# Making both parts of a split on VectorE: the high part of 28 of 46 PSUM evacuations moves from ScalarE to VectorE

**Profile.** One profiled execution on the slowest core, in us unless ns is written; L12 is line 12 of the kernel. 1 busy time (PEld: TensorE's weight loads), 2 busy tenths in 40 slices (PEclk: granted clock), 3 DMA queues, 4 the chain that ended last, 5 costly groups with the idle time before them and its releaser, 6 DMA issues.

```text
span 777.8 us, 14444 instructions
## 1 busy us (share of the span) xinstructions
PE 669.9 (86%) x4918; PEld 394.2 (51%) x4918; DVE 525.2 (68%) x1787; ACT 440.1 (57%) x652; POOL 274.4 (35%) x438
## 2 busy tenths in 40 slices
PE   6688977786885789999999999998989998999957
PEld 5554543342342355655565655655565556565423
DVE  4487577974664655777677676777777777677746
ACT  4024644444333456767566765767676767676534
POOL 5813530256556303233323423223324322433401
PEclk9856787977666679999899989999999999999969
DMA  7754570123411345535171534435353526310371
GB/s 164 200 111 127 160 191 5 42 82 111 120 45 45 104 150 149 159 86 170 35 196 45 136 119 124 121 94 170 95 157 94 170 79 196 88 45 22 99 190 55
DMA packets 95569, 88.45 MB, mean 114 GB/s; under 512 B 8560, under 2 KB 82984, under 8 KB 95496
## 3 DMA queue, kind: packets, MB, share of 16 engines
q1 hardware_dynamic: 90600, 77.21, 36.1%
q0 software_dynamic: 4544, 9.35, 3.6%
q10 hardware_dynamic: 352, 0.97, 0.5%
HBM read 49.79 MB, written 21.32 MB: 91 GB/s over the span
## 4 chain that ended last, share of the span: by engine, by line
PE 65%; DVE 16%; issue 6%; ACT 5%; SPq 2%; DMA 2%; another core or an unknown queue 1%; ACTq 1%; POOL 1%; DVEq 0%
PE ov L912 18%; PE aux L875 15%; PE aux L973 10%; DVE junk L1112 7%; PE aux L925 4%; PE sc L895 3%; PE sc L829 3%; PE aux L930 2%; DVE maxes L1110 2%; ACT probs L780 2%; PE sc L830 2%; PE sc L831 2%; PE aux L953 1%; SPq L619 1%
## 5 line engine op out<-in xcount | busy, mean ns | idle before, releaser
L780 ACT ACTIVATE probs<-sc 128x1024 f32<-128x1024 f32 (+1 forms) x320 | 286.7, 941 | 206.9 <-PE sc L895 163.3
L875 PE MATMUL aux<-kT,qT 32*128 32x512 f32 (+3 forms) x768 | 202.5, 450 | 59.5 <-issue 17.6
L1112 DVE CUSTOM_DVE_ANT_0 junk<-aux,cst 128x512 bf16<-128x512 f32 (+3 forms) x512 | 219.8, 487 | 47.9 <-PE aux L875 38.5
L696 POOL TENSOR_SCALAR_AFFINE_SELECT probs<-probs 128x256 f32<-128x256 f32 x224 | 89.1, 411 | 305.2 <-ACT probs L780 299.6
L1110 DVE TENSOR_REDUCE maxes<-aux 128x1 f32<-128x512 f32 x256 | 163.4, 684 | 28.9 <-PE aux L875 20.9
L912 PE MATMUL ov<-probs,v 128*32 128x512 f32 (+3 forms) x1536 | 179.3, 558 | 0.8 <-POOL probs L696 0.5
L875 PEld LDWEIGHTS aux<-kT,qT 32*128 32x128 f32 x768 | 92.3, 200 | 143.6 <-issue 39.7
L895 PE MATMUL sc<-qT,kT 32*128 32x512 f32 (+3 forms) x768 | 142.7, 437 | 13.9 <-DMA qT<-mT 11.8
L711 POOL DMA_INDIRECT ys<-ysb,back x78 | 75.8, 972 | 102.3 <-DVE ysb L1160 56.5
L973 PEld LDWEIGHTS aux<-w2all,hid 128*128 128x128 f32 x624 | 78.7, 197 | 41.3 <-DVE maxes L1110 24.3
L973 PE MATMUL aux<-w2all,hid 128*128 128x128 f32 x624 | 91.2, 290 | 0.3 <-DVE kql L1049 0.2
(11 more groups left out here) (121 smaller groups left out, 589.4 us busy)
## 6 DMA issues: line engine op xcount, KB each, us to landing
w1b<-w_scr SPq DMA_DIRECT2D x39, 512.0 KB, 5.0
w2all<-in_L_ffn_W SPq DMA_DIRECT2D x39, 256.0 KB
xs<-ysb SPq DMA_DIRECT2D x13, 387.0 KB, 5.5
kT<-kqh SPq DMA_DIRECT2D x32, 128.0 KB
w_scr<-w1b SPq DMA_DIRECT2D x8, 512.0 KB, 3.3
qT<-kqh SPq DMA_DIRECT2D x30, 128.0 KB
xrow<-in_L_attn_x SPq DMA_DIRECT2D x7, 512.0 KB, 6.3
xsin<-xs SPq DMA_DIRECT2D x6, 516.0 KB
```

Source lines behind the costliest of these rows:

```text
L696: last_ = nc.gpsimd.affine_select(out=block_, in_=block_, compare_op=ALU.is_ge, fill=0.0, base=0, pattern=[[0, 2], [1, P]], channel_multip ...
L780: nc.scalar.activation(probs[:, s % 2, 2 * half:2 * half + 2, 0:cols], pair(part)[:, :, 0:cols], ACT.Exp).then_inc(sc_done, 1)
L875: last_ = nc.tensor.matmul(bank(part)[:, at:at + cols], qT[n % 3][rows, P * i:P * i + P], kT[n % 3][rows, k0:k0 + cols], start=True, stop= ...
L1112: last_ = nc.vector.tensor_tensor_reduce(out=junk[:, AUXI[part] % 3, at:at + cols], in0=src, in1=cmask[:, W - cols:W], scale=1.0, scalar=L ...
```

**Starting point.**

- time, median of 3 runs: 778.21 us (777.21 to 779.81)
- the profiled execution: 780.66 us, span 777.8 us, granted clock 0.884
- TensorE busy: 669.9 us (86%)
- VectorE busy: 525.2 us (68%), 1787 instructions
- ScalarE busy: 440.1 us (57%), 652 instructions
- GpSimd busy: 274.4 us (35%)
- chain that ended last: TensorE 65%, VectorE 16%, issue 6%, ScalarE 5%

**Computes.**

```python
x = L0_attn_x                                   # (4, 1024, 128) float32
xn = layernorm(x)
# attention: 16 heads of 8, causal
q, k, v = split(xn @ w_qkv)
att = softmax(where(causal, q @ k.T * 8 ** -0.5, -inf)) @ v @ w_proj + b_proj
# experts: 8 of them, hidden 512, the best two for each token
top, idx = top_k(xn @ Wg.T, 2)
gates = scatter(softmax(top), idx)
ffn = sum_e gates[e] * (gelu(xn @ W1[e] + b1[e]) @ W2[e] + b2[e])
return x + att + ffn
```

**Change tried.** For the 6 transposed-input tiles after the first two and for all 22 tiles of expert rows (the list `ALONE`), ScalarE has no instruction any more. VectorE waits for TensorE's transposes itself, copies the bank to the fp32r high part, waits for its own copy, and subtracts as before. The wait of the expert rows for the hidden products of the group before, which read the same buffer, moves to VectorE with the copy. q and k and the first two input tiles stay as they were. `SCHED` is the same.

```diff
+ALONE = [x for x in SCHED if (x[0] == "xt" and x[1] > 1) or x[0] == "rows_in"]
+HIGH = {x: i for i, x in enumerate(x for x in SCHED if x[0] in ("xt", "qk", "rows_in") and x not in ALONE)}
@@ scalar
-                elif what == "xt":
+                elif what == "xt" and part not in ALONE:
                     r = part[1]
                     act.wait_ge(aux_ready, AUXI[part] + 1)
                     nc.scalar.copy(xh[:, W * r:W * r + W], bank(part)[:, :]).then_inc(high_done, 1)
@@ scalar
-                elif what == "rows_in":
-                    f, i = part[1:]
-                    cols = BK * len(half_of(f, i))
-                    act.wait_ge(aux_ready, AUXI[part] + 1)
-                    if f > 0:
-                        act.wait_ge(sc_ready, PAIRI["hidden", f - 1, half_of(f - 1, i)[-1]] + 1)
-                    nc.scalar.copy(xsh[:, W * i:W * i + cols], bank(part)[:, 0:cols]).then_inc(high_done, 1)
@@ vector
             def low_part(part, dst, high, cols):
 
-                dve.wait_ge(high_done, HIGH[part] + 1)
+                if part in ALONE:
+                    dve.wait_ge(aux_ready, AUXI[part] + 1)
+                    link(nc.vector.tensor_copy(high, bank(part)[:, 0:cols]))
+                else:
+                    dve.wait_ge(high_done, HIGH[part] + 1)
                 nc.vector.tensor_tensor(dst, bank(part)[:, 0:cols], high.bitcast(F32), ALU.subtract).then_inc(aux_d, 1)
@@ vector
                 elif what == "rows_in":
                     f, i = part[1:]
                     cols = BK * len(half_of(f, i))
+                    if f > 0:
+                        dve.wait_ge(sc_ready, PAIRI["hidden", f - 1, half_of(f - 1, i)[-1]] + 1)
                     low_part(part, xsl[:, W * i:W * i + cols], xsh[:, W * i:W * i + cols], cols)
```

More of the change, by code:

```diff
@@ L343 @@
 PAIRI = {x: i for i, x in enumerate(PAIRS)}
-HIGH = {x: i for i, x in enumerate(x for x in SCHED if x[0] in ("xt", "qk", "rows_in"))}
+ALONE = [x for x in SCHED if (x[0] == "xt" and x[1] > 1) or x[0] == "rows_in"]
+HIGH = {x: i for i, x in enumerate(x for x in SCHED if x[0] in ("xt", "qk", "rows_in") and x not in ALONE)}
 NORMS = {x: i for i, x in enumerate(x for x in SCHED if x[0] == "norm")}
```

**Effect.** Change in run time: +0.52%.

The change made the kernel slower by half a per cent: 779.21 us (median of 42 runs, 771.22 to 796.88) against 776.06 us for the kernel before in the same comparison (42 runs, 767.75 to 784.92), ratio 1.0052 with a 95% interval of 1.0034 to 1.0071, so about 4.0 us (2.6 to 5.5). The ratio leaves out the longest runs of both kernels, so it is not the ratio of the two medians, and the profiled execution of the changed kernel, 785.79 us, was one of those.

The account below looks back on a forecast made before the run. It took the three aux banks, freed by VectorE after transposes, copy and subtraction, to bind. About +1.5 us for the longer chain and about -1 us for ScalarE were put at +0.4 us: 778.6 us, range 775.5 to 781.0.

Parts of the forecast that it names:

- likeliest outcome: Whole kernel: no measurable change, within 0.3%, chance 0.45, against 0.27 for faster and 0.28 for slower.
- What bounds the kernel there: Around the change, TensorE can't write the next product of maxima before VectorE, after transposes, copy and subtraction, frees a bank.
- VectorE's busy time: At the 28 tiles, the copy mostly fills VectorE's idle time: about 18 us more busy time, not added to the span.
- The growth of the chain: From transposes to subtraction: VectorE's copy takes 0.62 to 0.69 us; with its wait for itself, the chain grows 0.05 to 0.15 us.
- One hand-over of 0.02 us: In the chain that ends last, 0.02 us passes before the 0.59 us copy and again before the 0.70 us subtraction.
- How many tiles are on the path: Some 10 to 15 of the 28 tiles lie on the path, so the longer chain costs about +1.5 us.
- ScalarE's relief: Exponentials and the table load behind the copies start 0.2 to 0.6 us earlier, 4 of 22 copies come sooner: about -1 us.
- The sum: Whole kernel: about +1.5 us for the chain against about -1 us for ScalarE, put at +0.4 us, giving 778.6 us.
- The strongest rival: Freed ScalarE brings exponentials and hidden rows forward 0.2 us at 28 places: about 773 us; chance of faster 0.27.

**Why the prediction was right on the time and wrong on its likeliest outcome.**

**The main cause.** Each tile of 512 columns has its PSUM bank freed 0.18 us later (0.11 at the input tiles and in the first expert group), and TensorE waits for that bank. The copy in the chain from transposes to subtraction takes 692 ns on VectorE where it took 587 on ScalarE (0.10 us), and from the second expert group on it starts 0.07 us later after the transposes; 0.01 us is VectorE's wait for itself. Two copies instead of one made a stretch with two full tiles (512 columns each) 1.48 us longer for 1.44 us more chain; the change made such a stretch 0.36 us longer, at the same granted clock. Summed over 17 full expert tiles and the input tiles that is 3.3 to 3.7 us, where about 4.0 us (2.6 to 5.5) were measured.

**What bounds the kernel there.** The prediction named the three PSUM banks that TensorE's products take in turn, and the chain (transposes, copy, subtraction) that frees them. That was right.

**VectorE's busy time is no cost where it was idle.** The prediction had the 18 us of added work fill idle time. Right, and shown: with ScalarE's copies left in place and 28 reductions put ahead of VectorE's waits, which raised its busy time by 15.3 us, the kernel took 0.9968 of the time before (0.9939 to 0.9997), and full-clock stretches stayed within 0.03 us.

**The growth of the chain.** The prediction had 0.05 to 0.15 us a tile; it is 0.18. The copy was to take 0.62 to 0.69 us, and took 0.69; the lower end was mis-summed, as 225 ns for 72 columns and 440 columns more at one ns each make 0.665. The term left out is the start. One hand-over of 0.02 us had been taken for both engines, and VectorE keeps to it where the transposes are all that the copy waits for: there the chain grew by 0.11 us, inside the forecast. At 20 of the 22 expert tiles the copy also waits for the hidden products of the group before, by a wait that the change put ahead of that for the transposes, and there VectorE starts 0.09 us after TensorE. By an estimate from these rows, 16 full tiles x 0.07 us, about 1.1 us of the loss came with that second wait and not with the engine; no run has tested what another order of the waits would give. The Trainium skill, "VectorE: DVE Perf Modes", in the section on the TRN2 errata, gives (N+151)/0.96 ns for an fp32 tensor_tensor add of N columns, which is 691 ns for 512; the subtraction, measured at 691 ns, agrees. The copy out of PSUM took as long, 692 ns.

**How many tiles are on the path.** The prediction took 10 to 15 of 28; the stretches at full clock fit all 17 expert tiles with 512 columns paying in full, those with 256 columns nothing, and the six input tiles 0.3 to 0.7 us together. At +1.5 us for this term the prediction was about 2 us short. The chain that ended last, in the kernel before, has the first tile of 8 of the 11 groups and the second of none, since the second was level with the first product for the hidden units. A tile that is level with the path is not on it in the trace, and pays almost in full as soon as it gets longer: the products of TensorE behind it took 0.54 us before and 0.71 with the change. With the low part left out and the bank freed by the copy alone, 0.54 us sooner than before, they took 0.49: such stretches shortened by 0.53 to 0.58 us, the first tile's share, and the second tile gave almost nothing.

**ScalarE's relief.** The step that failed outright, where the growth of the chain and the number of tiles were mis-sized. The prediction set about -1 us against the dearer chain for exponentials and table loads that start sooner. The table load does start sooner, by 1.56 us in one full-clock stretch, and nothing comes of it: with ScalarE given a copy of a constant at the same places, stretches at full clock were the same as with the change to 0.03 us. ScalarE only waited longer for TensorE's scores, 176.4 us ahead of its exponentials in an execution of 773.2 us span where it had been 163.3 us (168.0 in the run with the reductions, at the same span).

**The sum.** The forecast was +1.5 us for the chain and -1 us for the relief, put down as +0.4 us, with no measurable change as the likeliest outcome, and 3.3 to 3.7 us are traced. Without the -1 us, with the measured growth at 17 tiles, the same sum would have called the kernel slower. The time of 778.6 us came near the measured 779.21 us partly by luck: the first three runs of the kernel before had a median of 778.21 us, where 42 runs have 776.06; from that, +0.4 us would have given 776.5.

**The other side.** The strongest rival, a freed ScalarE that brings the kernel to 773 us, did not come: with ScalarE kept busy at those places the stretches took no longer, so there was nothing to win by freeing it.

**What to carry to other kernels.**

When a step of a serial chain moves to another engine, compare the two engines at that step alone: its duration and its start after the event, and with the start every wait that stands ahead of the instruction, and in which order. Idle time on the receiving engine makes the move free in busy time, never in latency, and relief of the giving engine counts only if a wait on it ends last. Where a kernel's time jitters by a per cent with the granted clock, a difference of half a per cent is best read from stretches between fixed instructions at the same clock; here they repeated to 0.03 us.

**What the runs showed of the hardware.**

- With one wait ahead of its copy, VectorE started 0.02 us after TensorE's last transpose, as ScalarE did, and in the run that had both wait for the transposes they started together. With a second wait put ahead of the wait for the transposes, VectorE started 0.09 us after TensorE, and the chain showed an entry of its queue between. ScalarE, with the two waits in the other order, had started after 0.02 us. Whether the order or the engine makes this difference, no run shows.
- Out of PSUM, 512 fp32 columns took 692 ns on VectorE and 587 ns on ScalarE, 256 columns 423 and 373 ns.
- With additions of 512 columns, both inputs in SBUF, on VectorE, GpSimd's sends took 997 ns where they had taken 972, its clearing of the probabilities, which reads SBUF, 419 ns for 411, and the additions 724 ns on average, up to 839. With a maximum over the same columns (676 ns) the sends took 968 ns and the clearing 409. The Trainium skill, "SBUF — State Buffer", section "Who interferes with whom", says that a VectorE instruction with two SBUF inputs contends with a GpSimd instruction that reads SBUF, and that tensor_reduce never contends on trn2; these two runs agree.
- The span of one and the same kernel goes with its mean granted clock by 4 to 5 us for 0.01 (4.8 and 4.6 in two sets of runs, each to within about 1.3). The changed kernel's seventh stretch took 39.73 us at 0.91 and 37.02 us at full clock. Why one execution is granted less than another, these runs don't show.
